# A graph network and a mixture of experts on one core: one offset load for 32 chunks in place of 10, a drain ahead of each send, and 36 products whose sums nobody reads

## The chip, the cores and the metric

The kernel is one program on one core of a Trainium2 chip. The metric is its device time in microseconds. Each kernel is run several times; the median of the runs is compared, and one more execution is taken by the hardware profiler. The engines are TensorE (PE, with its weight loads as PEld), VectorE (DVE), ScalarE (ACT), GpSimd (POOL) and SyncE (SP).

## The reference

There are 2,500 nodes of 256 features, 40,000 edges sorted by their target, and 8 edge types. Two graph layers come first, then a mixture of 8 experts, each with a residual:

```python
def _rgcn_layer(x, W, self_w, b, src, dst, edge_type, num_nodes):
    xW = jnp.einsum('ni,rio->rno', x, W)
    agg = segment_sum(xW[edge_type, src], dst, num_segments=num_nodes)
    return agg + x @ self_w + b

h = relu(layer(layernorm(x), W1, ...));  x = x + layer(h, W2, ...)
# experts: idx = argmax(softmax(layernorm(x) @ gate_w + gate_b)); capacity 391 rows for each expert
hmid = relu(einsum('ecd,edf->ecf', buf, w1) + b1);  ybuf = einsum('ecf,efd->ecd', hmid, w2) + b2
x = x + nan_to_num(ybuf[idx, pos] * prob * kept)
```

## The kernel before, in words

The edges are cut into 313 chunks of 128. In each layer a chunk goes through four engines. GpSimd gathers the 128 source rows from the table in memory into one of 20 ring slots (`gather`, line 514); 9 chunks of each layer are fetched row by row by SyncE and ScalarE instead. VectorE writes a one-hot matrix of the chunk's keys (type and target, `one_hot`, line 1220). TensorE multiplies rows and one-hot matrix into one of three PSUM banks (`sum_chunk`, line 839), and VectorE adds that bank into a running sum `accum` at a column offset that depends on the data (`add_chunk`, line 1224). TensorE may be three banks ahead of the adding. The nodes are done in 20 blocks of 128: when a block's edges have been added, TensorE multiplies its sums by the weights of the eight types (`weight_step`, line 873, 16 products of 256 columns a block, spread over the chunks that follow; those of the last block come in one go). ScalarE or VectorE takes the block's result.

The column offsets are in a row `off_i` in SBUF, and VectorE's queue reads them into registers:

```python
if c % OFFSETS == 0:
    dve.load(off_regs, off_i[0:1, c:c + OFFSETS])
    offs = [dve.snap(r, min_val=0, max_val=SPAN) for r in off_regs]
```

These are lines 1355 to 1357. SyncE and ScalarE read the source rows of their own chunks in the same way, 32 registers a load (lines 409 and 686).

In layer two the experts are chosen in four batches of blocks (0 to 5, 6 to 11, 12 to 16, 17 to 19), in steps of VectorE's `route` laid between the chunks. `add_block` (line 1237) adds a block's result to its rows; `turn_x` (line 885) transposes them; `tokens_before` (lines 901 to 905) counts tokens ahead of a token. GpSimd scatters each block's rows to the slots of its experts (`dispatched`, line 551). The last batch runs behind the last chunk. Each engine then looks at `passes_i` (line 325) and branches around a long block that is only for graphs that don't fit one pass (TensorE: line 987).

The experts are next. SyncE loads the 392 slots of expert 0 (line 464), TensorE transposes them (`turn_slots`, line 1023), ScalarE and VectorE split them in a high and a low part, and TensorE makes three products for each tile of weights (lines 1014 to 1016, 392 columns each). Each expert takes 48 products for the first matrix, 48 for the second. VectorE computes the result (`result`), and GpSimd scatters it to the output (`send`, line 563), in two parts for the last expert.

Of the kernel before, what the change touches and what calls it, by code (L numbers as in the profile page):

```python
# [15 lines left out]
P = 128  # L16
# [7 lines left out]
EDGE_ROWS = (CHUNKS - 1) // EDGE_TILES  # L24
RING = 20
HOTS = 10
OFFSETS = 10
SUMS = 3
CLAIM = 5
PLACES = -(-CHUNKS // OFFSETS) * OFFSETS  # L30

# [54 lines left out]
def turn_after(b):  # L86
    return max(2, b * PER_BLOCK - 8)


def self_after(b):  # L90
    return max(6, b * PER_BLOCK - 4)
# [13 lines left out]
def added_after(b):  # L105
    return finish_after(b) + 2
# [10 lines left out]


NORM_STEPS, CHOICE_STEPS = 6, 13


def routing_chunk(j, step):
# [14 lines left out]
def build(nc, io, out):  # L137
    with ExitStack() as ctx:
        def sb(name, shape, dt=F32):
            return ctx.enter_context(nc.sbuf_tensor(name, shape, dt))  # L140
# [23 lines left out]
        ident = sb("ident", [128, 128])  # L164
        tri = sb("tri", [P, P])
        here = sb("here", [P, NK])
        ones = sb("ones", [128, 128])
# [96 lines left out]
        block_sum = [bank[i][:, 0:D] for i in (2, 3, 7)]  # L264
# [69 lines left out]
        def fetched(chunks, l, i):  # L334

            return (l * len(range(i % 2, len(chunks), 2)) + i // 2 + 1) * P * 16
# [137 lines left out]
        def _(pool):  # L474
# [82 lines left out]
            def send(half, v, part=None):  # L557

                e = half * 2 + v
                pool.wait_ge(y_result, e + 1 + (part or 0))  # L560
                pool.sem_inc(L[1]["claimed"], 1)
                for j in range(SLOT_TILES) if part is None else range(2 * part, 2 * part + 2):
                    pool.indirect_dma_start(  # L563
                        out, bass.IndirectOffsetOnAxis(ap=slot_info[v][:, j, 0:1], axis=0), y_out[v][:, j, :], None,
                        bounds_check=N - 1, oob_is_err=False).then_inc(y_sent[v], 16)
# [244 lines left out]
        def _(pe):  # L810
# [67 lines left out]
            def turn_x(k, nth=0):  # L878

                pe.wait_ge(L[1]["evicted"], nth * NK + k + 1)  # L880
                pe.wait_ge(L[1]["cols_in"], nth * NK + turned_until(min(added_after(k) + 1, CHUNKS) if not nth else CHUNKS)[0])
                if nth or k:
                    pe.wait_ge(x_taken, nth * NK + k)
                for h in range(H):
                    last = nc.tensor.transpose(turned_bank[1][:, h, :], x_rows[:, k, h * 128:(h + 1) * 128], ident[:, :])
                last.then_inc(x_turned, 1)

            def gate(k, nth=0):

                pe.wait_ge(gate_in, 2 * 16)  # L890
                pe.wait_ge(x_taken, nth * NK + k + 1)
                for h in range(H):
                    last = nc.tensor.matmul(gate_bank[:, k, :], turned_x[:, k % 2, h, :], gate_w[:, h, :],
                                            start=(h == 0), stop=(h == H - 1))
                last.then_inc(gate_used, 1)
# [20 lines left out]
            def route(j, nth=0):  # L916
                k0, k1 = BATCHES[j]
                for k in range(k0, k1):
                    if nth or k >= NK - 2:
                        turn_x(k, nth)  # L920
                        if nth or k > NK - 2:
                            if k > k0:
                                gate(k - 1, nth)
                gate(k1 - 1, nth)
                tokens_before(j, nth)
# [12 lines left out]
            for l in range(2):  # L938
                S, F = L[l], again[l]
                for c in range(CHUNKS):  # L940
                    if c in SINGLE:
                        i = SINGLE.index(c)
                        pe.wait_ge(single_in[i % 2], fetched(SINGLE, l, i))
                    elif c in BY_ACT:
                        i = BY_ACT.index(c)
                        pe.wait_ge(act_single_in[i % 2], fetched(BY_ACT, l, i))
                    else:
                        pe.wait_ge(S["slot"][PLACE[c] % RING], (PLACE[c] // RING + 1) * 16)
                    pe.wait_ge(S["hot"], c + 1)
                    if c >= SUMS:  # L950
                        pe.wait_ge(S["added"], c + 1 - SUMS)
                    if c in SINGLE:
                        sum_chunk(S, c, single[:, SINGLE.index(c) % 2, :])
                    elif c in BY_ACT:
                        sum_chunk(S, c, act_single[:, BY_ACT.index(c) % 2, :])
                    else:
                        sum_chunk(S, c, ring[:, PLACE[c] % RING, :])
                    for b in range(NK):
                        if c == turn_after(b):
                            if l == 0:  # L960
                                rows_normalised(pe, b + 1)
                            else:
                                pe.wait_ge(L[0]["evicted"], NK)
                            turn(S, b)
                        if c == self_after(b):
                            pe.wait_ge(weights_in[l], 2 * H * 16)
                            pe.wait_ge(gnn_bias_split, 1)
                            self_step(S, l, b)
                        for w in w_steps_after(b, c) if b < NK - 1 else ():
                            weight_step(S, l, b, w)  # L970
                    if l == 1 and c == 30:
                        sum_gate()
                    for k in range(NK - 2) if l == 1 else ():
                        if c == added_after(k) + 1:
                            turn_x(k)
                        if c == added_after(k) + 2:
                            gate(k)
                    for j in EARLY_BATCHES if l == 1 else ():
                        if c == routing_chunk(j, NORM_STEPS + CHOICE_STEPS - 5) + 1:
                            tokens_before(j)  # L980
                for w in range(W_STEPS):
                    weight_step(S, l, NK - 1, w)
                if l == 1:
                    route(LATE_BATCH)

                passes = passes_of(pe)
                with pe.If(passes > 1):
                    with pe.Fori(1, passes) as k:
                        pe.wait_ge(F["starts"], k)
                        nc.tensor.matmul(starts_bank, ones[0:1, 0:P], start_row[:, :], start=True, stop=True)\  # L990
                            .then_inc(F["starts_wide"], 1)
                        with pe.Fori(0, GROUPS - 1) as g:
                            sum_group(S, k, g)
                        sum_group(S, k, GROUPS - 1, LAST_CHUNKS)
                        pe.wait_ge(S["added"], k * CHUNKS + CHUNKS)
                        for w in range(W_STEPS):
                            r, h = w // H, w % H
                            last = nc.tensor.matmul(block_sum[0][0:WIN, :], accum[:, h, r, 0:WIN], weights[l][:, h, r, :],
                                                    start=(w == 0), stop=(w == W_STEPS - 1))
                        last.then_inc(F["pass_done"], 1)  # L1000
                    pe.wait_ge(F["back_in"], 2 * (2 + l) * 16)
                    for b in range(NK):
                        turn(S, b, 1)
                        self_step(S, l, b, 1)
                        nc.tensor.matmul(block_sum[b % len(block_sum)], ident[:, :], ring[:, b, :], start=False, stop=True)\
                            .then_inc(S["w_done"], 1)
                    if l == 1:
                        for j in range(len(BATCHES)):
                            pe.wait_ge(slots_ready, len(BATCHES) + j)
                            route(j, 1)  # L1010

            def products(to, hi, lo, x_hi, x_lo, first, last):

# [75 lines left out]
        def _(dve):  # L1089
            V = nc.vector  # L1090
            off_regs = [dve.alloc_register(f"off{i}") for i in range(OFFSETS)]

# [253 lines left out]
            for l in range(2):  # L1346
# [7 lines left out]
                for c in range(CHUNKS):  # L1354
# [3 lines that stand above are left out]
# [4 lines left out]
                    if c:  # L1362
                        dve.wait_ge(S["added"], c)
                    add_chunk(c, accum[:, :, :, bass.ds(offs[c % OFFSETS], WIN)]).then_inc(S["added"], 1)
                    if c + HOTS < CHUNKS:
# [139 lines left out]
```

## Time and profile before

| | before |
|---|---|
| median of 3 runs | 1031.75 us (1030.85 to 1032.94) |
| the profiled execution | 1029.95 us |
| its span | 1028.2 us |
| TensorE busy | 877.3 us (85%) |
| GpSimd busy | 643.4 us (63%) |
| VectorE busy | 592.4 us (58%) |
| ScalarE busy | 220.6 us (21%) |

A group of instructions in the profile stands with its line, engine, operation and tiles, its busy time, the mean duration, and the idle time of the engine ahead of it with what ended it. A product of two f32 operands is two records of TensorE, a transpose and a product of the fp32r type one. Times are microseconds from the start of the span unless marked ns. The granted clock is a share of 2.4 GHz.

### The profile page before, as it was taken

What the parts mean: (1) busy time and instruction counts of PE and PEld (TensorE: products, weight loads), DVE (VectorE), ACT (ScalarE), POOL (GpSimd) and SP (SyncE); (2) the same over time, 40 slices, a digit from 0 to 9 for tenths busy, and PEclk for the clock granted to TensorE, in tenths of its full rate; (3) what the DMA queues carried; (4) which work ended last, traced back from release to release, by engine and by line L of the source; (5) the groups of instructions that cost most, each with busy time, mean ns of one, the idle gap of its engine ahead of it and who ended that gap; (6) DMA issues with size and microseconds to landing.
All of it is one profiled execution on the core that took longest, in us unless ns stands there. A gap on an engine that the chain in (4) does not pass through costs nothing.

```text
span 1028.2 us, 23372 instructions
## 1 busy us (share of the span) xinstructions
PE 877.3 (85%) x5196; PEld 770.7 (75%) x5196; DVE 592.4 (58%) x1747; ACT 220.6 (21%) x324; POOL 643.4 (63%) x687
## 2 busy tenths in 40 slices
PE   1488898998998989779988988998999946999992
PEld 1467786877677778668776877887888836999992
DVE  6744554554544545245565564656656634799994
ACT  4001111211111111201111111212111114566661
POOL 3577777777777777277777777777777740031223
PEclk9989998999999999869999988999999977999996
DMA  8434536444446443134435434444443423736530
GB/s 258 128 110 137 176 113 192 120 116 146 121 114 228 120 146 112 50 112 114 147 110 146 122 113 146 119 117 114 118 117 112 151 70 93 207 117 182 179 95 19
DMA packets 75658, 133.84 MB, mean 130 GB/s; under 512 B 19244, under 2 KB 51017, under 8 KB 75512
## 3 DMA queue, kind: packets, MB, share of 16 engines
q0 software_dynamic: 32400, 84.73, 28.6%
q1 hardware_dynamic: 35084, 40.89, 12.9%
q10 hardware_dynamic: 8027, 6.66, 2.1%
q8 instruction: 45, 0.74, 0.3%
q14 instruction: 102, 0.83, 0.3%
HBM read 113.10 MB, written 22.48 MB: 132 GB/s over the span
## 4 chain that ended last, share of the span: by engine, by line
PE 45%; POOL 22%; issue 13%; DMA 10%; DVE 6%; DVEq 2%; ACT 0%; SPq 0%; POOLq 0%; ACTq 0%
POOL ring L514 21%; PE bank L839 14%; PE bank L873 12%; DMA ring<-table,src_rows 8%; PE bank L1014 5%; PE bank L1015 4%; PE bank L1016 4%; DVE accum L1224 3%; PE bank L860 2%; DMA rows<-in_x 1%; DVEq L1356 1%; PE bank L1038 1%; PE bank L1023 1%; PE bank L862 1%; DMA slot_rows<-dispatched 1%
## 5 line engine op out<-in xcount | busy, mean ns | idle before, releaser
L514 POOL DMA_INDIRECT ring<-table,src_rows x608 | 577.9, 951 | 210.4 <-issue 193.7
L839 PEld LDWEIGHTS bank<-hot,ring 128*128 128x128 f32 x2432 | 361.2, 202 | 132.0 <-DMA ring<-table,src_rows 91.7
L839 PE MATMUL bank<-hot,ring 128*128 128x112 f32 x2432 | 395.9, 292 | 66.2 <-DMA ring<-table,src_rows 55.4
L1224 DVE TENSOR_TENSOR accum<-bank,accum 128x224 f32 x626 | 245.1, 392 | 350.2 <-PE bank L839 316.2
L873 PE MATMUL bank<-weights,accum 128*128 128x256 f32 x1280 | 381.3, 397 | 1.3 <-DVE accum L1224 1.3
L873 PEld LDWEIGHTS bank<-weights,accum 128*128 128x128 f32 x1280 | 211.7, 199 | 9.1 <-DVE accum L1224 1.5
L1220 DVE TENSOR_SCALAR hot<-key_iota,key 128x112 f32<-128x112 f32 x626 | 183.7, 296 | 0.0
L563 POOL DMA_INDIRECT out<-y_out,slot_info x32 | 35.9, 1122 | 136.5 <-DVE y_out L1439 129.5
L643 ACT ACTIVATE accum<-empty_rows 128x2048 f32<-128x2048 f32 x37 | 70.8, 1913 | 203.5 <-PE bank L873 186.7
L630 ACT ACTIVATE rows<-bank 128x256 f32<-128x256 f32 x20 | 7.7, 385 | 236.2 <-PE bank L873 236.2
L625 ACT ACTIVATE turned_rows<-bank 128x256 f32<-128x256 f32 x40 | 15.4, 385 | 155.7 <-PE bank L851 147.4
L1014 PE MATMUL bank<-slot_hi,w_hi 128*128 128x392 f32 x128 | 44.4, 347 | 1.2 <-DVE slot_lo L1445 1.2
L1014 PE MATMUL bank<-mid_hi,w_hi 128*128 128x392 f32 x128 | 44.4, 347 | 0.0
L1015 PE MATMUL bank<-slot_lo,w_hi 128*128 128x392 f32 x128 | 44.1, 345 | 0.0
L1016 PE MATMUL bank<-slot_hi,w_lo 128*128 128x392 f32 x128 | 44.1, 344 | 0.0
L1015 PE MATMUL bank<-mid_lo,w_hi 128*128 128x392 f32 x128 | 43.6, 341 | 0.0
L1016 PE MATMUL bank<-mid_hi,w_lo 128*128 128x392 f32 x128 | 43.5, 340 | 0.0
L768 ACT ACTIVATE mid_full<-bank,bias_cols 128x392 f32<-128x392 f32 x64 | 37.7, 589 | 22.2 <-PE bank L1016 22.2
L860 PE MATMUL bank<-weights,turned_rows 128*128 128x256 f32 x160 | 42.0, 386 | 0.0
L860 PEld LDWEIGHTS bank<-weights,turned_rows 128*128 128x128 f32 x160 | 30.6, 194 | 4.0
L1455 DVE TENSOR_TENSOR mid_lo<-mid_full,mid_hi 128x784 fp32r<-128x784 f32 x32 | 31.2, 976 | 2.4
L551 POOL DMA_INDIRECT dispatched<-rows,slot_to x20 | 19.9, 996 | 15.5 <-DVEq L1313 9.8
(175 smaller groups left out, 642.6 us busy)
## 6 DMA issues: line engine op xcount, KB each, us to landing
until_experts<-table SPq DMA_DIRECT2D x1280, 1.0 KB
until_experts<-table ACTq DMA_DIRECT2D x1024, 1.0 KB
w_raw<-in_L_ffn_w SPq DMA_DIRECT2D x16, 1024.0 KB, 6.6
ring<-table,src_rows POOLq DMA_INDIRECT x608
dispatched<-empty_rows SPq DMA_DIRECT2D x16, 393.5 KB
weights<-in_L_gnn_W SPq DMA_DIRECT2D x4, 1024.0 KB, 7.4
slot_rows<-dispatched SPq DMA_DIRECT2D x8, 392.0 KB
slot_res<-dispatched SPq DMA_DIRECT2D x8, 392.0 KB
```

What stands on the lines that cost most here:

```text
L514: pool.indirect_dma_start(ring[:, q, :], None, table[l], bass.IndirectOffsetOnAxis(ap=src_rows[:, c:c + 1], axis=0),).then_inc(L[l]["slot" ...
L563: pool.indirect_dma_start(out, bass.IndirectOffsetOnAxis(ap=slot_info[v][:, j, 0:1], axis=0), y_out[v][:, j, :], None, bounds_check=N - 1, ...
L643: nc.scalar.activation(accum[:, :, :, held(b)].rearrange("c h r n -> c (h r) n"), zeros[:, None, 0:P].to_broadcast([128, H * R, P]), ACT.C ...
L768: nc.scalar.activation(mid_full[:, t, :], bank[t % 2][:, 0:SLOTS], ACT.Relu, bias=bias_cols[:, bass.ds(e * FT + t, 1)]).then_inc(mid_out, 1)
L839: last = nc.tensor.matmul(chunk_sum[c % SUMS][:, h, :], rows_in[:, h * 128:(h + 1) * 128], hot[:, c % HOTS, :], start=True, stop=True)
L860: nc.tensor.matmul(block_sum[b % len(block_sum)], turned_rows[:, b % 2, h, :], weights[l][:, h, R, :], start=(h == 0), stop=False)
L873: ins = nc.tensor.matmul(block_sum[b % len(block_sum)], accum[:, h, r, held(b)], weights[l][:, h, r, :], start=False, stop=(w == W_STEPS - 1))
L1014: nc.tensor.matmul(to, hi, x_hi, start=first, stop=False)
L1015: nc.tensor.matmul(to, hi, x_lo, start=False, stop=False)
L1016: return nc.tensor.matmul(to, lo, x_hi, start=False, stop=last)
L1220: V.tensor_scalar(hot[:, u % HOTS, :], key_iota[:, :], key[:, bass.ds(column, 1)], None, ALU.is_equal).then_inc(S["hot"], 1)
L1224: return V.tensor_tensor(at, chunk_sum[u % SUMS].rearrange("c h (r n) -> c h r n", r=R), at, ALU.add)
```

## The change

`OFFSETS` goes from 10 to 32: VectorE loads 32 registers each 32 chunks, at chunks 0, 32, ... 288. The row of offsets has 320 places either way. `send` begins with a drain of GpSimd, except for the two parts of the last expert. Behind the branch of line 987 and ahead of the first `turn_slots`, TensorE makes 36 products of the identity by a matrix of ones, 128 columns each, into a bank whose content nobody reads any more. They wait for nothing.

```diff
-OFFSETS = 10
+OFFSETS = 32
...
+KEEP_BUSY = 36
...
                 e = half * 2 + v
+                if part is None:
+                    pool.drain()
                 pool.wait_ge(y_result, e + 1 + (part or 0))
...
+            for _ in range(KEEP_BUSY):
+                nc.tensor.matmul(block_sum[2][:, 0:P], ident[:, :], ones[:, :], start=True, stop=True)
+
             def products(to, hi, lo, x_hi, x_lo, first, last):
```

## Rows read from the trace of the kernel before

**Rows 1.** Waits of GpSimd in both layers: total us, times, longest.
```profile
POOL ring L514 <- PE bank L839: 16.8, 55, 0.3
```

**Rows 2.** GpSimd in order of time, its last gather of layer two: start, duration, operation.
```profile
811.16 0.95 POOL L514 DMA_INDIRECT ring<-table,src_rows  x1 [0.30 <-issue]
```

**Rows 3.** TensorE in order of time, from its last block to the experts.
```profile
823.99 7.17 PE L873 MATMUL bank<-weights,accum 128*128 128x256 f32 x32 [1.31 <-DVE accum L1224]
...
841.33 0.60 PE L905 MATMUL bank<-carry,ones 128*128 128x24 f32 x2
...
854.90 1.57 PE L1023 MATMUL bank<-ident,slot_rows 98*128 98x98 f32 x8 [12.96 <-DMA slot_rows<-dispatched]
857.65 0.69 PE L1014 MATMUL bank<-slot_hi,w_hi 128*128 128x392 f32 x1 [1.19 <-DVE slot_lo L1445]
...
860.96 0.34 PE L1015 MATMUL bank<-slot_lo,w_hi 128*128 128x392 f32 x1
861.14 0.34 PE L1016 MATMUL bank<-slot_hi,w_lo 128*128 128x392 f32 x1
...
867.75 0.84 PE L1023 MATMUL bank<-ident,slot_rows 98*128 98x98 f32 x8
```

**Rows 4.** Register loads by line: ns least/median/most, first and last start.
```profile
L1356 DVEq TENSOR_LOAD <-off_i x64: 1061/1898/5820, 37.0 to 816.2; - x64
...
L1357 DVEq FUSED_REGOPS  x64: 101/226/239, 38.4 to 819.5; - x64
...
L409 SPq TENSOR_LOAD <-until_experts x40: 2032/2133/6357, 35.1 to 740.5; - x40
```

**Rows 5.** The offset load of line 1356 between 814 and 820.
```profile
L1356 DVEq TENSOR_LOAD <-off_i x1: 3239/3239/3239, 816.2 to 816.2; - x1
```

**Rows 6.** VectorE in order of time, at the last three chunks of layer two.
```profile
816.27 0.41 DVE L1136 TENSOR_SCALAR rows<-rows,norms 128x256 f32<-128x256 f32 x1
819.81 0.39 DVE L1224 TENSOR_TENSOR accum<-bank,accum 128x224 f32 x1 [3.13 <-issue]
...
823.54 0.39 DVE L1224 TENSOR_TENSOR accum<-bank,accum 128x224 f32 x1
```

**Rows 7.** Waits of TensorE between 799 and 832.
```profile
PE bank L873 <- DVE accum L1224: 1.3, 1, 1.3
PE bank L885 <- DVE rows L1237: 0.9, 1, 0.9
```

**Rows 8.** The page's costliest groups: busy, mean ns, idle time before with its releaser.
```profile
L563 POOL DMA_INDIRECT out<-y_out,slot_info x32 | 35.9, 1122 | 136.5 <-DVE y_out L1439 129.5
...
L1014 PE MATMUL bank<-slot_hi,w_hi 128*128 128x392 f32 x128 | 44.4, 347 | 1.2 <-DVE slot_lo L1445 1.2
...
L551 POOL DMA_INDIRECT dispatched<-rows,slot_to x20 | 19.9, 996 | 15.5 <-DVEq L1313 9.8
```

**Rows 9.** Waits of TensorE between 377 and 427, the end of layer one.
```profile
PE bank L839 <- DVE accum L1224: 0.6, 2, 0.5
```

**Rows 10.** TensorE in order of time, f32 products at both clocks.
```profile
106.48 2.05 PE L839 MATMUL bank<-hot,ring 128*128 128x112 f32 x8 [4.67 <-DMA ring<-table,src_rows]
108.32 1.80 PE L873 MATMUL bank<-weights,accum 128*128 128x256 f32 x4
109.96 0.59 PE L839 MATMUL bank<-hot,ring 128*128 128x112 f32 x4
110.39 0.61 PE L873 MATMUL bank<-weights,accum 128*128 128x256 f32 x2
...
433.07 3.60 PE L839 MATMUL bank<-hot,ring 128*128 128x112 f32 x12 [6.48 <-DMA ring<-table,src_rows]
```

**Rows 11.** TensorE's branch of line 987 between 790 and 860: ns, start.
```profile
L987 PEldq COMPARE_BRANCH  x1: 3767/3767/3767, 840.7 to 840.7; - x1
```

**Rows 12.** Stretches: length, busy PE, PEld, DVE, ACT, POOL, granted clock, DMA share, GB/s.
```profile
444.40:447.70 3.30, 3.30 (x17) 3.30 (x17) 1.59 (x5) 0.38 (x1) 2.39 (x4) 0.50 0.39 114
...
857.00:860.70 3.70, 3.05 (x9) 3.05 (x10) 0.57 (x1) 0.59 (x1) 0.00 (x0) 0.50 0.18 45
```

## The prediction

> **What bounds the kernel now.** I read the waits first, then the order of time at the two places where one engine hands over to another. The reader is to see that the kernel has three stretches with three different limits.
>
> In both graph layers GpSimd is the limit. It never waited for the ring of 20 slots: every wait put down to TensorE is 0.3 us long, its usual step between two gathers [rows 1]. So a stall of VectorE or TensorE inside a layer costs nothing as long as the 20 slots cover it. The last gather of layer two starts at 811.16 [rows 2]. Only behind this point and the like one of layer one, and for the last chunks ahead of them, can TensorE or VectorE set the time: the next layer starts when TensorE has summed its last block, and so do the experts after layer two.
>
> The last stretch is the experts. TensorE goes idle after line 905 (841.33), starts the first transposes at 854.90 when the rows of expert 0 land, after 12.96 us of idle time, and from 857.65 on runs products one behind the other [rows 3]. Time won at the start of the experts is won at the end.
>
> **The change part by part.**
>
> *Loads of offsets, 10 to 32 a load.* VectorE's queue reads its next offsets in chunk 10, 20, ... 310: 32 loads a layer, 64 in all, median 1.90 us, and 0.23 us of register work after each [rows 4]. After the change it is 10 a layer, the last ones at chunks 256 and 288; chunks 300 and 310 have none. What a load of 32 registers takes VectorE's rows don't show. From below it is the shortest load of ten, 1.06 us; from above the longest load in the rows, 6.36 us, of 32 registers on SyncE, whose median is 2.13 us [rows 4]. It is nearest to SyncE's rows, which have the same number of registers out of the same memory, so I take 2.1 us, and up to 0.7 us of register work (0.23 times 3.2). In the Trainium skill, "Runtime: NRT & Kernel Launch", section "Instruction fetch mechanics", a load costs about 200 ns a register; that would be 6.4 us for 32. The rows disagree: SyncE's 32 took a third of that.
>
> Of the 44 loads that go, nearly all lie inside the GpSimd bound and are worth nothing. The one that counts is that of chunk 310 in layer two. It took 3.24 us [rows 5]; VectorE had ended its work at 816.68 (816.27 and 0.41) and came to chunk 310 only at 819.81 [rows 6]. Behind it in VectorE's queue are the sum of block 17, which TensorE's transposes at line 885 want, and the last three chunks, which its last 32 products want. TensorE waited 0.9 us for the first and 1.3 us for the second [rows 7]. Without the load VectorE's work there, 3.73 us from 819.81 to 823.54 and 0.39 for the last, would end near 820.8; TensorE, dense but for its waits, gets to its last products about 821.8 in place of 823.99 [rows 3]. All of TensorE's 2.2 us of waits is returned, and what is late next is TensorE itself. The 32 products, the late batch's routing and the dispatch hang on it one by one, so the 2.2 us reach the experts. GpSimd issues the dispatches of 17 blocks meanwhile; it had 9.8 us to spare ahead of the late batch's three [rows 8] and does not become the bound.
>
> Layer one ends otherwise. TensorE waited for VectorE only 0.6 us in its last 50 us [rows 9]. After the change a longer load stands at chunk 288 where one of ten stood at 290. VectorE is then away for some 2.8 us; TensorE may run two chunks ahead, 0.88 us each at full clock (a pair of 0.43 us for each chunk's sums [rows 10] and as much for its part of a block), and waits the rest. I take 0.2 us gained, between nothing and 0.6. In layer two chunk 288 lies ahead of a wait for gathers, and I take nothing.
>
> *The drain ahead of each send.* Seven of the nine sends get one, ahead of a wait in which GpSimd idles anyway: 129.5 us before the 32 scatters of line 563, nearly all for VectorE's result [rows 8]. What hides it is that wait, some ten us or more a send; the drain is covered unless a drain takes longer than that. The two last parts have none. Cost nothing. If the cover were gone it would delay the next expert's scatters, behind which only the end of the kernel waits.
>
> *The 36 products (the dummies).* TensorE's queue takes the branch around the second passes at 840.7, and that takes 3.77 us [rows 11]: the products can start at 844.5, the rows land at 854.9, so there are 10.4 us. Both points move with layer two, the distance between them doesn't. Each product of two f32 operands is two records. At half clock 8 such records of 112 columns took 1.84 us (106.48 to 108.32), 0.46 us a product; at full clock four took 0.43 (109.96 to 110.39), 0.215 us a product [rows 10]. 128 columns should not be much longer.
>
> They start on the 1.2 GHz level. In rows the clock came back to 2.4 GHz after dense work of 3.3 us at 857.65 [rows 3, 12] and about 3.4 us at 106.48 [rows 10], but near line 839's chunks at 433.07, with rows still trickling in, it was still 0.50 at 447.70 [rows 10, 12]. The dummies are dense, so I put the low part at 3.1 to 6 us. With t us of it, the whole takes t + (36 - t/0.46) x 0.215 = 7.74 + 0.53t: 9.4 to 10.9 us, against 10.4 of cover. They end between one microsecond early and half a microsecond late; I charge 0.3 us.
>
> What they buy: the eight transposes took 1.57 us at the low clock and 0.84 at the high one (867.75), 0.73 less. The first ten products took 3.31 us (857.65 to 860.96), where the later step is 0.18 us (860.96 to 861.14), that is 1.8, or 1.5 us less [rows 3]. Together 2.2; less 0.3 is 1.9 us. The 128 first products of all experts waited 1.2 us in all, and that before the very first [rows 8]: VectorE and ScalarE, which work from TensorE's results, keep ahead of it, so the gain stays.
>
> **Sum.** 2.2 + 0.2 + 1.9 = 4.3 us. The profiled execution took 1029.95 us (span 1028.2, so 1.75 lie around it); that gives 1025.65. It was 1.8 us under the median of the runs, 1031.75; against the median I say 1027.4 us.
>
> **Rivals.**
> - *The clock is not there when it is wanted.* The products end early, TensorE idles, idles again 1.2 us between transposes and products, and the clock is back at half; or it rises only at the end of the dummies, which makes them late by about what they win. For it: the slow return at 433.07. Against: the dense returns. Then only 2.2 to 2.5 us of the loads remain: 1029.3.
> - *The dummies run at half clock all through (the other side).* 36 x 0.46 = 16.6 us from 844.5, to 861.1, 6.2 us after the rows land. Less 2.4 from the loads it is 3.8 us slower, 1035.5; if the clock is high at their end, 1.6 slower. It decides from the point where they end 2.4 us (low clock) or 4.6 us (high clock) late. Rows of f32 chunks at half clock for 14 us [rows 10, 12] speak for it, the row at 106.48 against it.
> - *The loads give nothing*, because another wait of VectorE's takes the place of chunk 310's (the routing steps of the third batch stand in the same stretch), or TensorE is held elsewhere. Only the clock's 1.9 us remain: 1029.9.
> - *A load of 32 is long*, priced at the longest in the rows, 6.36 us and 0.7 of register work: VectorE is away 7.1 us at chunk 288, 1.8 of it covered by the two chunks. TensorE loses up to 5.3 us in layer one, where its last 30 us are dense; in layer two about 3, as it still waits for gathers after chunk 288. With 2.2 and 1.9 gained: some 4 us slower, 1035.9. It is the outcome of the register rule of the Trainium skill's page named above. SyncE's median [rows 4] is against it.
> - *Nothing moves*: both terms vanish, 1031.7.
>
> **How the numbers follow.** The forecast of 1027.4 has 0.56 (its own range 1026.2 to 1028.8), the missing clock 0.18, loads that give nothing 0.10, dummies at half clock 0.07, long loads 0.04, nothing 0.05. Faster by over 0.2% (what a measurement of this kernel tells from no change, here 2.1 us) takes the forecast, and two thirds of the two rivals that lie at 1029.3 and 1029.9 (the bound is at 1029.7): 0.75. Within 0.2%: the rest of those two and the last, 0.14. Slower: 0.11. The range that leaves out no more than 2 in 10 goes from 1025.5 (2.2, 0.6 and 2.2 us with no charge for the dummies, less the runs' own scatter of 1.2) to 1030.4 (the first and third rival, and half a microsecond of scatter).
>
> **What the profile after would show.** Twenty loads at line 1356 of about 2.1 us; no wait of TensorE for VectorE in the last 20 us of layer two; the last 32 products 2.2 us earlier against the last gather. 72 records on a new line, the first six to thirteen pairs at double step, beginning about 3.8 us after the branch; the granted clock 1.00 at the first transposes of expert 0, whose step to the first product is unchanged, and the first products at 0.18 us. The start of the transposes less than half a microsecond after the rows land. The end of the experts as far behind their first product as before, less 1.5. The prediction is wrong if the clock is 0.50 at those products, if the dummies end over a microsecond after the landing, or if VectorE's idle time at its new load reaches TensorE.

## The result and the profile after

| | before | after |
|---|---|---|
| median of the runs beside each other | 1032.35 us (4 runs, 1030.85 to 1035.28) | 1020.12 us (4 runs, 1018.15 to 1022.57) |
| the profiled execution | 1029.95 us | 1018.99 us |
| its span | 1028.2 us | 1017.2 us |

The ratio is 0.9885, with a 95% interval of 0.9862 to 0.9908: some 12 us faster, 9.5 to 14.2. The forecast was 1027.4 in a range of 1025.5 to 1030.4. The direction was right; the gain is nearly three times the forecast's, and outside its range.

The two profiled executions differ by 11.0 us. Cut at points that both have, the difference lies here (each stretch is the difference of two starts in the order of time; the rows of before are [rows 2, 3] and those below):

| stretch | before | after | change |
|---|---|---|---|
| start to last gather of layer two | 811.16 | 810.54 | -0.6 |
| last gather to TensorE's last 32 products | 12.83 | 9.86 | -3.0 |
| from there to the transposes of expert 0 | 30.91 | 31.04 | +0.1 |
| first transpose to first product | 2.75 | 2.21 | -0.5 |
| first product to last send | 161.40 | 159.96 | -1.4 |
| last send to the end of the span | 9.1 | 3.6 | **-5.5** |

The largest term is one for which the forecast had no line. First the end of the kernel before: GpSimd's last two sends in order of time, then the instructions of the line that closes the block on every engine (line, engine's queue, count, ns least/median/most, first and last start).

```profile
1017.78 0.96 POOL L563 DMA_INDIRECT out<-y_out,slot_info  x1 [0.90 <-DVE y_out L1439]
1019.05 0.96 POOL L563 DMA_INDIRECT out<-y_out,slot_info  x1 [0.30 <-issue]
```

```profile
L138 DVEq DRAIN  x1: 700/700/700, 1016.2 to 1016.2; - x1
...
L138 POOLq DRAIN  x1: 6123/6123/6123, 1021.8 to 1021.8; - x1
L138 SPq EVENT_SEMAPHORE  x1: 17/17/17, 1028.1 to 1028.1; - x1
```

GpSimd's wait for the last scatter to land ends at 1021.6, and the other engines are done. The span still runs for over 6 us: GpSimd is in the drain that the program has at its end. The semaphores of the other engines come right behind it, at 1028.1. Then the same two views of the changed kernel, and the seven new drains of line 562:

```profile
1012.34 0.96 POOL L566 DMA_INDIRECT out<-y_out,slot_info  x1 [0.90 <-DVE y_out L1446]
1013.61 0.96 POOL L566 DMA_INDIRECT out<-y_out,slot_info  x1 [0.30 <-issue]
```

```profile
L139 DVEq DRAIN  x1: 698/698/698, 1010.8 to 1010.8; - x1
...
L139 POOLq DRAIN  x1: 702/702/702, 1016.3 to 1016.3; - x1
```

```profile
L562 POOLq DRAIN  x7: 5231/5457/6262, 841.8 to 988.7; - x7
```

The closing drain takes 0.70 us in place of 6.12. The seven drains stand where GpSimd waits for VectorE's result anyway, 10 us and more a send, so nothing is late for them. Their durations of 5.2 to 6.3 us are not their price: the queue takes a drain while the scatters ahead of it still run. The one taken at 894.9 ended at 900.1, and the last scatter ahead of it had ended at 898.8, so 1.4 us of it stand alone (1.4 to 1.9 us for six of the seven, 3.8 us for the first, which has all gathers ahead of it). What GpSimd had to clear at the end, it clears in its idle time. What it is that a drain clears, no view shows; the runs below show what its time depends on.

TensorE in order of time, the parts that answer to [rows 3]:

```profile
811.89 0.68 PE L842 MATMUL bank<-hot,ring 128*128 128x112 f32 x4
...
820.40 7.15 PE L876 MATMUL bank<-weights,accum 128*128 128x256 f32 x32
...
828.34 0.41 PE L888 MATMUL bank<-ident,rows 128*128 128x128 f32 x2 [0.56 <-ACT turned_x L660]
...
838.07 0.60 PE L908 MATMUL bank<-carry,ones 128*128 128x24 f32 x2
841.17 10.25 PE L1017 MATMUL bank<-ones,ident 128*128 128x128 f32 x72 [2.51 <-issue]
851.44 0.89 PE L1030 MATMUL bank<-ident,slot_rows 98*128 98x98 f32 x8
853.65 0.45 PE L1021 MATMUL bank<-slot_hi,w_hi 128*128 128x392 f32 x1 [1.32 <-DVE slot_lo L1452]
853.93 0.34 PE L1022 MATMUL bank<-slot_lo,w_hi 128*128 128x392 f32 x1
854.12 0.34 PE L1023 MATMUL bank<-slot_hi,w_lo 128*128 128x392 f32 x1
```

The 72 records are the 36 dummies, and the transposes follow them with no wait. At the new load of chunk 288 VectorE reached TensorE, which by the forecast's own list was a sign of being wrong. TensorE waited 0.67 us there, and at 793.11 again, 0.30 us for a gather, so it had caught up and the wait cost nothing that the trace shows:

```profile
790.81 0.67 PE L842 MATMUL bank<-hot,ring 128*128 128x112 f32 x4 [0.67 <-DVE accum L1231]
```

The waits of TensorE between 799 and 832, which answer to [rows 7]; both of VectorE's are gone:

```profile
PE bank L888 <- ACT turned_x L660: 0.6, 1, 0.6
PE bank L896 <- ACT turned_x L660: 0.2, 1, 0.2
```

The register loads and the register work behind them, answering to [rows 4]:

```profile
L1363 DVEq TENSOR_LOAD <-off_i x20: 2098/2104/2394, 36.7 to 787.3; - x20
```

```profile
L1364 DVEq FUSED_REGOPS  x78: 53/226/239, 39.1 to 789.9; - x78
```

TensorE in windows: from and to, length, busy time and records, granted clock, share of the DMA engines, GB/s.

```profile
840.00:844.00 4.00, 2.83 (x13) 0.50 0.10 27
844.00:848.00 4.00, 4.00 (x32) 0.84 0.06 9
848.00:850.00 2.00, 2.00 (x20) 1.00 0.84 227
850.00:852.00 2.00, 1.99 (x20) 1.00 1.03 328
852.00:854.00 2.00, 0.68 (x6) 1.00 0.95 308
854.00:857.00 3.00, 3.00 (x19) 1.00 0.16 40
```

### The profile page after: what moved, and what is told of

Its sections match the earlier page's. It is cut to its first block, busy times and chain, and to the rows that moved or that the text cites. A ratio compares the mean times of both kernels' runs of the same rounds, so it can differ in the third digit from the quotient of the medians.

```text
span 1017.2 us, 23496 instructions
## 1 busy us (share of the span) xinstructions
PE 883.7 (87%) x5268; PEld 779.4 (77%) x5268; DVE 591.7 (58%) x1747; ACT 220.4 (22%) x324; POOL 643.3 (63%) x687
## 4 chain that ended last, share of the span: by engine, by line
PE 58%; POOL 13%; DMA 11%; issue 10%; DVE 5%; DVEq 2%; ACT 0%; SPq 0%; POOLq 0%; ACTq 0%
PE bank L842 19%; PE bank L876 17%; POOL ring L515 12%; DMA ring<-table,src_rows 10%; PE bank L1021 5%; PE bank L1022 4%; PE bank L1023 4%; PE bank L863 2%; DVE accum L1231 2%; PE bank L1017 1%; DMA rows<-in_x 1%; PE bank L865 1%; DVEq L1364 1%; PE bank L1045 1%; PE bank L854 1%
## 5 line engine op out<-in xcount | busy, mean ns | idle before, releaser
L1227 DVE TENSOR_SCALAR hot<-key_iota,key 128x112 f32<-128x112 f32 x626 | 181.2, 292 | 0.1
L552 POOL DMA_INDIRECT dispatched<-rows,slot_to x20 | 19.9, 995 | 12.9 <-DVEq L1320 7.1
```

The lines of the kernel that those rows point to most:

```text
L1227: V.tensor_scalar(hot[:, u % HOTS, :], key_iota[:, :], key[:, bass.ds(column, 1)], None, ALU.is_equal).then_inc(S["hot"], 1)
```

## The experiments

All were compared with the kernel before on the same chip, so each ratio has its own base. The three parts of the change come first, each alone.

**The drains alone.**

```diff
+                if part is None:
+                    pool.drain()
                 pool.wait_ge(y_result, e + 1 + (part or 0))
```

> The kernel before with the drains of the sends alone. My theory now: GpSimd's closing drain, 6.12 us long in the kernel before and 0.70 in the changed one, has work left over from all indirect DMAs since the last drain, and the drains in the sends do that work where GpSimd idles. It expects a closing drain of about 0.7 us and a kernel 5 to 6 us faster than before. The rival, that the drains are hidden and free as predicted and the closing drain got short for another reason (the clock, the earlier end), expects no change within 1 us and a closing drain near 6 us.

Measured: 1027.75 us against 1032.39, ratio 0.9943 (0.9924 to 0.9962), 4.6 us less. Its closing drain:

```profile
L138 POOLq DRAIN  x1: 702/702/702, 1026.2 to 1026.2; - x1
```

The drains, which the forecast had at nothing, are the largest of the three parts by the medians, though the intervals of the drains and the loads overlap. The closing drain is 5.4 us shorter; that is all of their effect that the trace shows.

**The longer loads alone** (`OFFSETS = 32`).

> The kernel before with 32 offsets a load alone. If the load at chunk 310 is what held layer two's tail, the last 32 products come 2.2 to 3.0 us earlier behind the last gather, and the kernel is 2 to 3 us faster with a closing drain still near 6 us. If the shorter tail of the changed kernel came with the other edits or by chance, it is within 1 us of before.

Measured: 1028.22 against 1032.39, ratio 0.9960 (0.9939 to 0.9980), 4.2 us less. The closing drain stays at 6123 ns. The last gather starts at 811.08 and the last 32 products at 820.72, 9.64 behind it (12.83 before).

**The dummies alone.**

```diff
+            for _ in range(36):
+                nc.tensor.matmul(block_sum[2][:, 0:P], ident[:, :], ones[:, :], start=True, stop=True)
```

> The kernel before with the 36 products alone. Clock theory: the granted clock is 1.00 at the first transposes of expert 0, the first ten products take 1.8 us in place of 3.3, and the kernel is 1.5 to 2.3 us faster. Rival (the clock's gain is lost to dummies that end late): the transposes start over a microsecond later behind their loads than before, and the kernel is within 1 us of before.

Measured: 1029.62 against 1032.39, ratio 0.9977 (0.9955 to 0.9999), 2.8 us less. TensorE in order of time:

```profile
846.16 10.18 PE L1013 MATMUL bank<-ones,ident 128*128 128x128 f32 x72 [2.31 <-issue]
856.53 0.89 PE L1026 MATMUL bank<-ident,slot_rows 98*128 98x98 f32 x8 [0.20 <-DMA slot_rows<-dispatched]
858.75 0.45 PE L1017 MATMUL bank<-slot_hi,w_hi 128*128 128x392 f32 x1 [1.32 <-DVE slot_lo L1448]
```

The wait of 0.20 us for the rows says that the dummies end just before the landing, not after it. The three parts sum to 11.6 us of medians, against 12.2 for the whole: they add up within the intervals, each of which is some 2 us to either side.

**Where the closing drain's time comes from.** First one drain more, ahead of the waits for the last scatters.

```diff
+            pool.drain()
             for v in range(2):
                 pool.wait_ge(y_sent[v], EXPERTS // 2 * SLOT_TILES * 16)
```

> The kernel before with one more drain of GpSimd behind the last send, ahead of its wait for the landings. If the closing drain's time is work left by the indirect DMAs that is done once, the added drain takes some 6 to 8 us and the closing one 0.7: the work is only begun 1.7 us earlier, beside the landing, and the kernel is 1 to 2 us faster. If every drain near the end of the program costs 6 us by itself, both take it and the kernel is 5 to 6 us slower.

Measured: 1032.36 against 1032.39, ratio 0.9995 (0.9972 to 1.0018). The added drain, and the closing one behind it:

```profile
L573 POOLq DRAIN  x1: 8033/8033/8033, 1022.8 to 1022.8; - x1
```

```profile
L138 POOLq DRAIN  x1: 41/41/41, 1031.1 to 1031.1; - x1
```

A second drain behind the first costs 0.04 us, so the price is not a fixed one of the closing block: the first drain pays. It began at 1022.8 while GpSimd's last scatter ran until 1024.73, and ended 6.1 us behind that. The end came 1.5 us sooner behind the last send (7.6 against 9.1), since the clearing then no longer waits for the transfer to land; the timing can't show that.

**One drain ahead of the send of expert 6.**

```diff
+            pool.drain()
             send(EXPERTS // 2 - 1, 0)
```

> The kernel before with one drain only, ahead of the send of expert 6, behind 652 indirect DMAs and with some ten us of idle time to hide in. If the work is left over from all indirect DMAs and done once by whichever drain comes first, this one drain suffices: it takes 6 us or more, the closing one 0.7 us, and the kernel is 5 to 6 us faster, as with seven. If each send needs its own drain, the closing one stays long.

Measured: 1027.76 against 1034.28, ratio 0.9945 (0.9917 to 0.9974). One drain does as well as seven: the closing one takes 0.71 us, as there. This drain ended 5.5 us behind the last scatter ahead of it, and the next scatter came behind 10.21 us of idle time, 10.19 in the kernel before: it was hidden.

**One drain ahead of the first send** (`pool.drain()` ahead of the loop over the sends).

> The kernel before with one drain only, ahead of the first send, so that the closing drain has the 32 scatters of the sends to itself. If the leftover grows with the number of DMAs (6.12 us for 660), the closing drain takes about 0.7 to 1.0 us. If it is the scatters of the output that leave it (each ends in rows that go to main memory one by one), it takes 3 to 6 us.

Measured, in a single execution: 1027.67. The closing drain then has 32 scatters behind the last drain:

```profile
L138 POOLq DRAIN  x1: 2680/2680/2680, 1023.0 to 1023.0; - x1
```

**One drain after the gathers of layer one.**

```diff
+                if l == 0:
+                    pool.drain()
                 passes = passes_of(pool)
```

> The kernel before with one drain behind the 304 gathers of layer one, where GpSimd idles 17 us. By the count the added drain takes about 2.8 us behind the last gather and the closing one about 3.3 us (356 DMAs). If what counts is not the number but whether any stands open, the closing drain stays at 6.1 us.

Measured, in a single execution: 1031.16. The added drain was in the queue from 397.8, and ended 2.7 us behind the last of 304 gathers. The closing drain still takes 6122 ns, with half the gathers cleared. So gathers are not paid one by one.

**One drain after the gathers of each layer** (the same without the condition), so that 52 scatters and no gather stand between it and the end.

> The kernel before with one drain of GpSimd behind the 304 gathers of each of the two layers, ahead of the passes that send the dispatches, and none in the sends. The closing drain then has 52 scatters ahead of it and no gathers. Theory A (the price is some 0.08 us for each scatter since the last drain, and about 1.8 us for what gathers leave, however many): the closing drain takes about 52 x 0.082 = 4.3 us in place of 6.1, and the end comes 1.8 us sooner. Rival B (the price is set by the number of all transfers since the last drain, up to a limit that 52 of them reach, or by scatters alone): it stays at 6.1 us. Rival C (scatters cost nothing here, gathers all): it takes 1 us or less.

Measured, in a single execution: 1032.69.

```profile
L138 POOLq DRAIN  x1: 4310/4310/4310, 1026.4 to 1026.4; - x1
```

That is theory A's 4.3 us. The end came 7.3 us behind the last send (9.1 before), 1.8 sooner. The total of one execution can't show that: its transposes of expert 0 began at 859.28, 4.4 us later than before. The added drains are not behind that, as far as the trace tells. Layer two began sooner than before (429.45 against 430.19), the second drain ended 2.7 us behind the last gather, and from TensorE's last 32 products to the transposes it took 30.45 us (30.91 before). The delay was there at the last 32 products already, at 828.84 (823.99 before), and 4.0 us of it lie between the last gather and them, in the stretch that varies from one execution to the next (see below).

**The changed kernel with one more drain**, ahead of the first part of the last expert.

```diff
-                if part is None:
+                if part != 1:
                     pool.drain()
```

> The changed kernel with one more drain of GpSimd, ahead of the first part of the last expert. The closing drain then has 4 scatters ahead of it in place of 8. If the price is some 0.08 us a scatter since the last drain, it takes 0.37 us in place of 0.70, and the end comes 0.3 us sooner behind the last send, which no comparison of times can show. The added drain begins right behind four scatters where GpSimd waited 1.5 us for the result; it may end up to 0.8 us behind that wait, which the 0.9 us of waiting ahead of the last part take up. If the closing drain has a fixed part instead, it stays at 0.7 us.

Measured: 1019.42 against 1032.94, ratio 0.9871 (0.9837 to 0.9905).

```profile
L562 POOLq DRAIN  x8: 4592/5460/6060, 841.7 to 1004.0; - x8
```

```profile
L139 POOLq DRAIN  x1: 371/371/371, 1016.2 to 1016.2; - x1
```

The closing drain took 0.371 us where 0.37 was expected. It is the fastest version here by profile (span 1016.8 against 1017.2), by a difference that the times don't resolve.

The closing drains together, by the scatters since the last drain:

| scatters since the last drain | gathers since | closing drain |
|---|---|---|
| 0 | 0 | 0.04 us |
| 4 | 0 | 0.37 us |
| 8 | 0 | 0.70 us |
| 32 | 0 | 2.68 us |
| 52 | 0 | 4.31 us |
| 52 | 304 | 6.12 us |
| 52 | 608 | 6.12 us |

The first five lie on one line: 0.04 us and 0.082 us a scatter (8 x 0.082 + 0.04 = 0.70; 52 x 0.082 + 0.04 = 4.3). The gathers add 1.8 us, whether 304 or 608 of them; why, and with how many that begins, stays open.

The line holds for the closing drains, which begin when the last scatter has landed. A drain right behind its transfers stands alone, behind the end of the last of them, for 1.4 to 1.9 us with 4 scatters (0.37 by the line), 2.7 us with 304 gathers (1.8), 3.7 and 3.8 us with 608 gathers and 20 scatters (3.5), 5.5 us with 608 and 44, and 6.1 us with 608 and 52 (as by the line). Why the small ones take a microsecond more is open.

**Which load counts.** With 20 offsets a load in the changed kernel (`OFFSETS = 20`), the last load is at chunk 300.

> The changed kernel with 20 offsets a load: loads at chunks 280 and 300, none at 288 and 310. If only the load at chunk 310 costs (theory of the prediction), it is within 1 us of the changed kernel, so 11 to 13 us faster than before. If the load at chunk 300, beside the routing of the third batch, costs too, TensorE waits again for VectorE in the last 20 us of layer two, and it is 1 to 2 us slower than the changed kernel.

Measured: 1024.39 against 1034.28, ratio 0.9897 (0.9856 to 0.9939). The loads take 1347 ns. The last 32 products came 12.9 us behind the last gather, as in the kernel before, which would say that this length gives nothing there. But TensorE was late before the last chunks began; its windows show the clock at half for a while:

```profile
790.00:794.00 4.00, 2.22 (x12) 1.00 0.35 102
794.00:798.00 4.00, 3.81 (x16) 0.60 0.41 126
798.00:802.00 4.00, 4.00 (x30) 0.97 0.40 117
```

So the last gather is a poor mark for this question; a later one of TensorE's own is better. From the first products of chunk 308 (the record of line 839 or 842 behind the count of the third batch) to the last 32 products:

| kernel | loads at | chunk 308 | last 32 products | between |
|---|---|---|---|---|
| before | 300, 310 | 812.85 | 823.99 | 11.14 us |
| changed | 288 | 811.89 | 820.40 | 8.51 us |
| longer loads alone | 288 | 812.20 | 820.72 | 8.52 us |
| changed, 20 a load | 300 | 815.92 | 824.43 | 8.51 us |

All sixteen traces agree: 11.00 to 11.41 us in the nine with a load at chunk 310, 8.51 or 8.52 in the seven without.

**The kernel before without the load at chunk 310.**

```diff
-                    if c % OFFSETS == 0:
-                        dve.load(off_regs, off_i[0:1, c:c + OFFSETS])
+                    if c % OFFSETS == 0 and c < 310:
+                        base, count = c, OFFSETS + (3 if c == 300 else 0)
+                        dve.load(off_regs[:count], off_i[0:1, c:c + count])
```

> The kernel before, with loads of ten as they are, except that the load at chunk 300 takes 13 offsets and that at chunk 310 is left out. Theory A (of the 44 loads that go with 32 offsets a load, the one at chunk 310 of layer two is what counts): TensorE's waits of 2.2 us for VectorE in the last 20 us of layer two are gone, the last 32 products come 2.2 to 3.1 us nearer to the last gather (12.8 us before), and the kernel is 2 to 3 us faster than before. Rival B: the gain of the longer loads comes from the many loads together (0.6 us came from ahead of the last gather, 4.2 us in the median of the runs): the distance shrinks by less than 1.5 us and the kernel is less than 1.5 us faster.

Measured: 1032.22 against 1031.20, ratio 0.9993 (0.9963 to 1.0023). The times do not decide it: the interval reaches 3.8 us below before and 2.4 above. Theory A expected 2 to 3 us and rival B less than 1.5; the middle of the interval is on B's side. Its trace has TensorE at half clock between 798 and 802, as in the run with 20 a load, and the last gather late at 813.27. The windows, and TensorE at the two marks:

```profile
794.00:798.00 4.00, 1.50 (x11) 1.00 0.38 112
798.00:802.00 4.00, 4.00 (x18) 0.57 0.48 132
```

```profile
818.10 0.68 PE L839 MATMUL bank<-hot,ring 128*128 128x112 f32 x4
...
826.62 3.70 PE L873 MATMUL bank<-weights,accum 128*128 128x256 f32 x16
```

They are 8.52 us apart, as with all the long loads, and both waits for VectorE are gone. (The view ends at 830, so its last group has 16 of the 32 records; the next such view ends at 828.)

**All loads long, but one of ten at chunk 310 as well.**

```diff
-OFFSETS = 10
+OFFSETS = 32
...
-                    if c % OFFSETS == 0:
-                        dve.load(off_regs, off_i[0:1, c:c + OFFSETS])
+                    if c % OFFSETS == 0 or c == 310:
+                        base, count = c, 10 if c == 310 else OFFSETS
+                        dve.load(off_regs[:count], off_i[0:1, c:c + count])
```

> The kernel before with 32 offsets a load, plus one extra load of ten at chunk 310 in each layer, where the kernel before has it. Theory A (the load at chunk 310 of layer two is what counts): TensorE again waits about 2 us for VectorE in the last 20 us of layer two, from chunk 307's products to the experts' first transposes it takes some 46.0 us as in the kernel before (43.0 with the long loads alone), and the kernel is less than 1.5 us faster than before. Rival B (the other 42 loads give it): those waits may be back, but the kernel stays 2.5 to 4.5 us faster than before, as with the long loads alone.

Measured: 1030.27 against 1032.94, ratio 0.9975 (0.9955 to 0.9994), 2.7 us less. That lies in rival B's 2.5 to 4.5 and above theory A's 1.5, though the interval, 0.6 to 4.6 us, leaves room for both. The trace has what theory A expected: TensorE's waits for VectorE are back, 1.1 us twice. TensorE at the same marks, with its wait; the distance is 11.12 us again:

```profile
813.01 0.68 PE L839 MATMUL bank<-hot,ring 128*128 128x112 f32 x4
...
824.13 4.15 PE L873 MATMUL bank<-weights,accum 128*128 128x256 f32 x18 [1.12 <-DVE accum L1224]
```

So the load at chunk 310 alone is worth 2.6 us of the tail: taking away only that one gives all of it, and keeping only that one gives none. But the times of both runs are on the side of rival B: without that load the kernel was no faster, and with it and all others long it was 2.7 us faster. What the loads gave ahead of the tail is therefore no small rest. The last gather starts at 812.3 in the mean of the nine traces with loads of ten (810.5 to 814.1) and at 810.9 in the mean of the six with 32 (810.5 to 811.7). The first products of chunk 308 start at 815.9 in the mean of the nine (812.8 to 819.0) and at 812.7 in that of the six (811.8 to 814.8). The 3.2 us between them and the 2.6 of the tail make 5.8, within the interval of the loads alone (2.1 to 6.3 us), whose middle is 4.2. Why TensorE reaches chunk 308 sooner with long loads is not shown, nor that the loads do it: these are means of a few single executions that scatter by up to 6 us.

**The number of dummies.** The changed kernel with `KEEP_BUSY = 24`:

> The changed kernel with 24 products ahead of the experts' first transposes in place of 36. In the changed kernel the transposes began without any wait directly behind the last of the 72 records, 5.18 us after the late load on the sync engine, so the rows of expert 0 may have been there earlier; nothing in that trace says when they landed. Theory A (the 36 ended a little late): the 48 records end at about 849, the transposes then begin when the rows land, at less than 5.18 us behind the load, the clock stays at 1.00 through the short gap, the first products keep their 0.18 us, and the kernel is up to 0.7 us faster than the changed one. Rival B: the rows land at about 5.2 us behind the load or later, TensorE idles some 2.5 us, and the clock is back at 0.50 at the transposes or the first products (0.33 us a step): 1.5 to 2.2 us slower than the changed kernel.

Measured: 1022.15 against 1031.20, ratio 0.9899 (0.9870 to 0.9928). Rival B's mechanism shows in the order of time and in the windows:

```profile
844.13 7.61 PE L1017 MATMUL bank<-ones,ident 128*128 128x128 f32 x48 [2.51 <-issue]
854.61 1.11 PE L1030 MATMUL bank<-ident,slot_rows 98*128 98x98 f32 x8 [2.87 <-DMA slot_rows<-dispatched]
856.91 0.69 PE L1021 MATMUL bank<-slot_hi,w_hi 128*128 128x392 f32 x1 [1.19 <-DVE slot_lo L1452]
857.40 0.53 PE L1022 MATMUL bank<-slot_lo,w_hi 128*128 128x392 f32 x1
```

```profile
851.00:854.00 3.00, 0.74 (x7) 1.00 0.90 263
854.00:858.00 4.00, 2.20 (x11) 0.64 0.77 259
858.00:862.00 4.00, 4.00 (x14) 0.50 0.00 1
```

The clock was still 1.00 while TensorE idled for 2.87 us, and went to half about when the transposes began. First product to last send took 162.2 us in place of 160.0.

With `KEEP_BUSY = 48`:

> The changed kernel with 48 products in place of 36, the other side. At the full clock 12 more take 12 x 0.215 = 2.6 us and all of it comes behind the landing of the rows, since the 36 already ended where the transposes begin: the transposes begin 2.6 us later and the kernel is 2 to 3 us slower than the changed one, 8 to 10 us faster than the one before. If there was room behind the 36, that is the rows came later than their end by some hidden step, it is less than 1 us slower.

Measured: 1022.14 against 1031.20, ratio 0.9904 (0.9874 to 0.9935).

```profile
841.69 13.66 PE L1017 MATMUL bank<-ones,ident 128*128 128x128 f32 x96 [2.46 <-issue]
855.19 0.84 PE L1030 MATMUL bank<-ident,slot_rows 98*128 98x98 f32 x8
```

The transposes begin 13.50 us behind the first dummy in place of 10.27, with no wait, and first product to last send stays at 160.0. By the ratios both numbers give 1.5 to 2 us less than 36, in separate comparisons whose intervals overlap that of 36; the traces say by what: too few lose the clock (2.3 us), too many are late (3.2 us, where 2.6 was expected).

## Why the prediction missed

**The drain: this step failed.** The prediction said of it "Cost nothing", and held that only its cover matters. That it costs nothing where it stands was right: seven drains, all hidden. What was missed is that a drain clears something which a later one must clear otherwise, and that the kernel ends with one. It is worth 5.4 us in the traces (6.12 less 0.70) and 4.6 in the medians. The row that would have shown it stood in the trace of before, the closing drain of 6123 ns at 1021.8 quoted above; the prediction followed the path up to the experts and left the 9.1 us behind the last send as they were. From that one row the size could not be had, but a gain of up to 6.1 us belonged in the range: the sum with all of it would have been 1021.3. The drain is not the only reason why the range was missed: without its 4.6 us the whole change still gave 7.6 by the medians, where 4.3 was the sum.

**The loads: right on the tail, too small in size.** A load of 32 takes 2.10 us; 2.1 was taken from SyncE's rows [rows 4]. The rule of the Trainium skill in "Runtime: NRT & Kernel Launch", section "Instruction fetch mechanics", of some 200 ns a register, which it gives for budgeting the register loads that the runtime puts in, would make it 6.4; for these loads from SBUF this case's trace disagrees. The rival of the long load falls with it. The tail in layer two gave 3.0 us against the last gather (2.6 against chunk 308), where 2.2 was forecast: the waits of 2.2 are gone and TensorE was also held in smaller steps that no wait row named. The forecast had TensorE at 821.8 for them; it was there at 820.4, 0.6 of that from the earlier last gather. VectorE was away for the forecast's 2.8 us at the load of chunk 288 (787.3 to about 790.1), and TensorE's wait of 0.67 us there, in layer two, where nothing was expected, was taken up by its next wait for a gather. Layer one had 0.2 in the forecast; from its first gather to that of layer two it took 398.17 us before and 398.09 after, 0.1 less. Alone, the loads measured 4.2 us, 1.8 more than the 2.4 forecast. The forecast held that the loads inside GpSimd's stretch "are worth nothing"; whether that is what failed is open. All that the runs show is that chunk 308 came earlier in the traces with long loads, and that the load at chunk 310 alone doesn't account for the times.

**The dummies: right in mechanism and nearly in size.** They began 3.67 us after the branch (837.5 to 841.17; 3.8 forecast), took 10.25 us (9.4 to 10.9), and the clock was at its 2.4 GHz level at the transposes. The transposes took 0.89 us (0.84 forecast) and the products step by 0.18. The gain in the trace is 0.5 ahead of the first product and 1.4 behind it, 1.9 to 2.0 in all. From SyncE's load of the rows to the transposes it took 5.18 us (5.45 before), where the forecast had charged 0.3 for dummies that end late; in the twelve traces in which TensorE waits for the rows this takes 4.87 to 5.50, so nothing was lost there that can be told. Behind the first product the trace of before flatters the kernel without dummies: its clock was back 3.3 us after the first product, in the longer loads alone only some 6 us after it, and first product to last send takes 161.4 to 162.7 us in the ten traces without dummies (161.95 in the mean) against 159.9 to 160.2 in the four with 36. So the gain there is 1.9 in the mean rather than 1.4. Alone they measured 2.8 us, 0.1 to 4.6. Twelve dummies fewer lose the clock and twelve more are late, so the rivals on the clock and on half clock all through are both excluded for 36.

**The sum.** In the two traces compared, 5.5 behind the last send were missing, the loads were short by 0.8 in the tail, the last gather was 0.6 earlier where 0.2 was forecast, and the dummies were as forecast. A range worked out from the rows quoted could not hold a term that no quoted row carried.

## What to carry to other kernels

Read the end of the span as carefully as its middle: whatever stands between the last useful instruction and the end is on the path. Where GpSimd issues many indirect transfers, its closing drain is one such thing, and a single drain in an idle stretch late in the kernel takes it off the path. And before a dense stretch of TensorE, filler products have to end close to the moment when the data land (2.9 us early and 3.2 us late each gave back most of the gain here); move their number both ways to find it.

## What the runs showed of the hardware that was not expected

- The closing drain of GpSimd behind 0, 4, 8, 32 and 52 indirect scatters took 0.04, 0.37, 0.70, 2.68 and 4.31 us; with 304 or 608 gathers besides the 52, 6.12 us. A drain right behind 4 scatters stood alone for 1.4 to 1.9 us.
- A register load of VectorE took 1.06 us at the least for 10 registers, 1.35 in the median for 20 and 2.10 for 32.
- The granted clock fell to half for a short while between 786 and 814, ahead of the last gather, in three executions of sixteen (0.57, 0.60 and 0.57 in windows of 4 us, behind windows in which TensorE was busy 1.50, 2.22 and 2.30 us; in the longer loads alone a window of 2.19 us busy was followed by 1.00). In two of the three, which have no load at chunk 310, the last 32 products came 13.4 and 12.9 us behind the last gather, where the other traces without that load have 9.6 to 11.7. They also came late, 15.9 to 16.8 us behind it where the kernel before has 12.8, in three traces whose clock stood at 1.00 from 786 to 814, so the clock is not the only cause. One trace could show the effect of that load only from a mark behind this stretch.
